# Lightning attention: ScalarE swaps the head halves of four projections in ten

### What does this kernel compute?

```python
def _apply_rope(x, cos, sin):
    x1, x2 = jnp.split(x, 2, axis=-1)
    rot = jnp.concatenate([-x2, x1], axis=-1)
    return x * cos + rot * sin

q = (x @ Wq.T).reshape(b, s, NH, HD).transpose(0, 2, 1, 3)     # NH 16, HD 64
k = (x @ Wk.T).reshape(b, s, NKV, HD).transpose(0, 2, 1, 3)    # NKV 4
q = _apply_rope(q, cos, sin)
k = _apply_rope(k, cos, sin)
...
out = _lightning_attn(q, k, v, _slopes(NH), CHUNK)             # chunks of 128, a state carried over
```

### What was edited?

Projections 1, 3, 5 and 7 of each ten are made once on TensorE. ScalarE then copies each 32-row quarter of the PSUM bank into the neighbouring quarter's rows of a new buffer in SBUF, four copies of 32x512, and VectorE multiplies that buffer by the sine instead of a second bank. These projections use banks 6 and 7 in turn; projection 5 waits until projection 1 has been multiplied, 7 until 3. The other six are as before, on banks 4 and 5 (projection 9 on 6 and 7), with their wait for projection p - 2. VectorE keeps its order 0, 1, 2, ... ScalarE's copy for the previous norm is issued between the swaps of 5 and 7. Elsewhere two semaphores of the layer before (sums and differences, both raised by GpSimd in one order) are merged into one, with counts that stand for the same instructions.

```diff
-            act.wait_ge(net["p_diffs"], t + 1)
+            act.wait_ge(net["p_sums_diffs"], 2 * t + 2)
...
-            dve.wait_ge(net["p_sums"], t + 1)
+            dve.wait_ge(net["p_sums_diffs"], t + 1 + min(t, self.WHOLE))
...
-                           in1=bc(self.top[:, PH:PC, :], 2, PTOP), op=ALU.add).then_inc(net["p_sums"], 1)
+                           in1=bc(self.top[:, PH:PC, :], 2, PTOP), op=ALU.add).then_inc(net["p_sums_diffs"], 1)
-                           op=ALU.subtract).then_inc(net["p_diffs"], 1)
+                           op=ALU.subtract).then_inc(net["p_sums_diffs"], 1)
...
 
 
     ORDER = (8, 9, 0, 1, 2, 3, 4, 5, 6, 7)
+    SWAPS = (1, 3, 5, 7)
     STATS, APPLY, FORTH, TURN = 1, 3, 6, 8
 
     def __init__(self, net):
...
         self.s = a.take(4, GW)
         self.o = a.take(8, GW)
         self.state = a.take(2, 8, P)
+        self.swapped = a.take(2, GW)
 
     def pe(self, pe):
 
...
             for p, c in enumerate(self.ORDER):
                 i = 10 * g + p
                 w, wr = (self.wq[:, c, :], self.wqr[:, c, :]) if c < 8 else (self.wk[:, c - 8, :], self.wkr[:, c - 8, :])
-                if i >= 2:
-                    pe.wait_ge(net["l_rotated"], i - 1)
                 if p == 1:
                     pe.wait_ge(net["l_vk_copied"], 2 * g + 1)
-                pe.matmul(bank[4 + 2 * (p % 2)], w, xg, start=True, stop=True)
-                pe.matmul(bank[5 + 2 * (p % 2)], wr, xg, start=True, stop=True).then_inc(net["l_qk"], 1)
+                if p in self.SWAPS:
+                    if p >= 5:
+                        pe.wait_ge(net["l_rotated"], i - 3)
+                    pe.matmul(bank[self.swap_bank(p)], w, xg, start=True, stop=True).then_inc(net["l_qk"], 1)
+                else:
+                    if i >= 2:
+                        pe.wait_ge(net["l_rotated"], i - 1)
+                    pe.matmul(bank[4 + 2 * (p % 2)], w, xg, start=True, stop=True)
+                    pe.matmul(bank[5 + 2 * (p % 2)], wr, xg, start=True, stop=True).then_inc(net["l_qk"], 1)
                 if p == 0:
                     net.norm_pe_back(pe, n - 1)
                 if p == self.FORTH:
...
             act.wait_ge(net["l_v"], g + 1)
             act.activation(self.v.rearrange("p a b -> p (a b)"), net.pairs[3][:, :], ACT.Copy) \
                .then_inc(net["l_vk_copied"], 1)
-            net.norm_act(act, LN[2] + g - 1)
+            for p in self.SWAPS:
+                if p == self.FORTH + 1:
+                    net.norm_act(act, LN[2] + g - 1)
+                self.swap(act, g, p)
             act.wait_ge(net["l_kt"], g + 1)
             act.activation(self.ktok.rearrange("p a b -> p (a b)"), net.pairs[1][:, :], ACT.Copy) \
                .then_inc(net["l_vk_copied"], 1)
...
                 if p == self.APPLY:
                     net.norm_dve_apply(dve, LN[2] + g - 1)
                 i = 10 * g + p
-                b = 4 + 2 * (p % 2)
-                dve.wait_ge(net["l_qk"], i + 1)
+                if p in self.SWAPS:
+                    dve.wait_ge(net["l_swapped"], len(self.SWAPS) * g + self.SWAPS.index(p) + 1)
+                    straight, swapped = net.bank[self.swap_bank(p)], self.swapped[:, p // 2 % 2, :]
+                else:
+                    dve.wait_ge(net["l_qk"], i + 1)
+                    straight, swapped = net.bank[4 + 2 * (p % 2)], net.bank[5 + 2 * (p % 2)]
                 dst = self.q[:, c, :] if c < 8 else self.k[:, c - 8, :]
-                dve.tensor_tensor(out=dst, in0=net.bank[b], in1=self.cos[:, pos:pos + GW], op=ALU.mult)
+                dve.tensor_tensor(out=dst, in0=straight, in1=self.cos[:, pos:pos + GW], op=ALU.mult)
                 if i >= 2:
                     dve.wait_ge(net["l_summed"], i - 1)
-                dve.tensor_tensor(out=self.turned[:, p % 2, :], in0=net.bank[b + 1], in1=self.sin[:, pos:pos + GW],
+                dve.tensor_tensor(out=self.turned[:, p % 2, :], in0=swapped, in1=self.sin[:, pos:pos + GW],
                                   op=ALU.mult).then_inc(net["l_rotated"], 1)
             for k in range(GT):
                 t = g * GT + k
...
                                       in1=self.decay[:, kv * 4:kv * 4 + 4, :].rearrange("p a b -> p (a b)"),
                                       op=ALU.mult).then_inc(net["l_decayed"], 1)
                 self.update_add(dve, ch, t)
+
+    def swap_bank(self, p):
+
+        return 6 + p // 2 % 2
+
+    def swap(self, act, g, p):
+
+        net = self.net
+        i = 10 * g + p
+        act.wait_ge(net["l_qk"], i + 1)
+        if p >= 5:
+            act.wait_ge(net["l_rotated"], i - 3)
+        for quarter in range(4):
+            rows, swapped = slice(32 * quarter, 32 * quarter + 32), slice(32 * (quarter ^ 1), 32 * (quarter ^ 1) + 32)
+            ins = act.activation(self.swapped[swapped, p // 2 % 2, :], net.bank[self.swap_bank(p)][rows, :], ACT.Copy)
+        ins.then_inc(net["l_swapped"], 1)
 
     def update_fade(self, dve, ch, t):
```

### Where does the old version spend its time?

One profiled execution on the slowest core, in us unless ns is written; L12 is line 12 of the kernel. 1 busy time (PEld: TensorE's weight loads), 2 busy tenths in 40 slices (PEclk: granted clock), 3 DMA queues, 4 the chain that ended last, 5 costly groups with the idle time before them and its releaser, 6 DMA issues.

```text
span 909.2 us, 11658 instructions; the slowest of 8 cores (902.1 to 909.2 us)
## 1 busy us (share of the span) xinstructions
PE 807.0 (89%) x4024; PEld 414.8 (46%) x4052; DVE 566.4 (62%) x1706; ACT 323.5 (36%) x668; POOL 295.6 (33%) x231
## 2 busy tenths in 40 slices
PE   6889888888978989889999998887899989999876
PEld 3456456665755434344433333343343344444343
DVE  1776789999986664752342356567888433632566
ACT  2344524443320111013243362353455653323222
POOL 0002367777763771841000500201000013434320
PEclk9999999999999999999999999989999979999988
DMA  8200600000000600003000042143012000000200
GB/s 231 81 1 17 187 1 1 1 1 2 1 1 1 199 0 1 0 1 120 1 0 1 4 82 28 24 75 60 1 56 104 1 1 1 0 1 0 92 1 6
DMA packets 16628, 31.56 MB, mean 35 GB/s; under 512 B 4926, under 2 KB 13486, under 8 KB 15150
## 3 DMA queue, kind: packets, MB, share of 16 engines
q1 hardware_dynamic: 15802, 30.72, 12.4%
q0 software_dynamic: 768, 0.10, 0.1%
HBM read 28.91 MB, written 1.70 MB: 34 GB/s over the span
## 4 chain that ended last, share of the span: by engine, by line
PE 61%; DVE 22%; issue 8%; POOL 4%; ACT 3%; DMA 1%; POOLq 0%; SPq 0%; DVEq 0%; ACTq 0%
PE banks L1511 7%; PE banks L1526 5%; DVE work L937 4%; PE banks L2310 4%; DVE late_weights L2151 3%; PE banks L2311 3%; PE banks L1947 3%; PE banks L2354 3%; PE banks L1925 3%; PE banks L1906 3%; PE banks L649 2%; PE banks L635 2%; PE banks L1158 2%; PE banks L674 2%; PE banks L1122 2%
## 5 line engine op out<-in xcount | busy, mean ns | idle before, releaser
L1030 POOL TENSOR_TENSOR work<-work 128x1024 f32<-128x1024 f32 x62 | 120.1, 1968 | 53.6 <-DVE work L1008 40.2
L2151 DVE TENSOR_REDUCE late_weights<-banks 128x1 f32<-128x512 f32 (+3 forms) x192 | 94.9, 550 | 17.4 <-PE banks L1908 14.2
L1973 ACT ACTIVATE work<-banks 128x1024 f32<-128x1024 f32 (+3 forms) x96 | 73.6, 809 | 60.6 <-PE banks L1927 45.7
L937 DVE SCALAR_TENSOR_TENSOR work<-banks,work 128x1024 f32<-128x1024 f32 x64 | 76.5, 1213 | 14.6 <-PE banks L715 7.6
L1577 ACT ACTIVATE work<-banks,expert_weights 128x512 f32<-128x512 f32 x68 | 46.2, 686 | 91.7 <-PE banks L1511 91.7
L243 POOL TENSOR_TENSOR rstd<-variance_eps,constants 128x4 f32<-128x4 f32 (+1 forms) x17 | 16.9, 995 | 181.5 <-DVE variance_eps L227 181.4
L1511 PE MATMUL banks<-xT,expert_weights 128*128 128x512 f32 x136 | 74.3, 630 | 1.3 <-ACT work L1577 1.3
L2275 POOL DMA_DIRECT2D work<-late_weights x24 | 12.6, 531 | 180.3 <-DVE late_weights L2148 140.0
L649 PE MATMUL banks<-constants,work 128*128 128x128 f32 x512 | 68.2, 278 | 3.2 <-DVE expert_weights L951 3.1
L649 PEld LDWEIGHTS banks<-constants,work 128*128 128x128 f32 x512 | 60.6, 144 | 17.7 <-issue 7.8
L1906 PE MATMUL banks<-work 96*128 96x512 bf16 (+3 forms) x192 | 58.1, 340 | 6.5 <-DVE late_weights L2176 3.2
(11 more groups left out here) (346 smaller groups left out, 1552.0 us busy)
## 6 DMA issues: line engine op xcount, KB each, us to landing
expert_weights<-in_e_w SPq DMA_DIRECT2D x2, 2176.0 KB
late_weights<-in_t_tw SPq DMA_DIRECT2D x1, 2048.0 KB, 9.8
work<-split_q SPq DMA_DIRECT2D x32, 64.0 KB
expert_weights<-in_t_tw SPq DMA_DIRECT2D x1, 2048.0 KB, 7.6
work<-split_k SPq DMA_DIRECT2D x8, 192.0 KB
expert_weights<-in_e_wg SPq DMA_DIRECT2D x1, 1152.0 KB, 7.7
expert_weights<-in_e_wu SPq DMA_DIRECT2D x1, 1152.0 KB, 11.7
expert_weights<-in_e_wd SPq DMA_DIRECT2D x1, 1152.0 KB, 11.7
```

The costliest lines, as they stand in the source:

```text
L937: dve.scalar_tensor_tensor(out=weights, in0=net.pairs[(2, 0)[h % 2]][:, :], scalar=8.0, in1=weights, op0=ALU.is_gt, op1=ALU.mult).then_inc ...
L1030: return engine.tensor_tensor(out=e, in0=bc(fx[:, h, :], 2, PKEYS), in1=bc(ed[:, PH + h, :], 1, PKEYS), op=ALU.mult)
L1973: act.activation(self.e[:, n % 2, 2 * pair:2 * pair + 2, lo:GW], net.pairs[2 + pair][:, :].rearrange("p (q t) -> p q t", q=2)[:, :, lo:GW] ...
L2151: dve.reduce_max(self.m[:, r, 2 * it + half, h:h + 1], bank[:, 0:width], AX.X).then_inc(net["f_unit_read"], 1)
```

### What were the times without the change?

| what | before |
| --- | --- |
| median of 3 runs | 912.48 us (909.42, 912.48, 931.15) |
| the profiled execution, its time | 911.01 us |
| its span, slowest core (core 4) | 909.2 us |
| spans of the eight cores | 902.1 to 909.2 us |
| mean granted TensorE clock of the cores | 0.974 to 0.982 |
| PE / DVE / ACT / POOL busy over the span | 89% / 62% / 36% / 33% |
| stretch 297 to 318 us (projections of group 0): busy PE / DVE / ACT / POOL | 20.85 / 14.85 / 2.65 / 15.31 us, PE clock 1.00 |
| stretch 318 to 368 us: PE busy | 47.02 of 50.00 us, PE clock 1.00 |

### Faster or slower?

The edit cost 0.55% of the run time.

The change makes the kernel 0.55% slower: ratio 1.0055, 95% interval 1.0041 to 1.0069, about 5.0 us on the 911.72 us that 11 runs of the kernel before gave as their median. The changed kernel took 914.12 to 918.77 us in its undisturbed runs (median 915.96).

What follows compares the result with a forecast made beforehand. TensorE was taken as the projections' limit, but its 6.9 us saving was expected to become idle time behind serial swaps, each group ending 0.6 us later, 1.2 us in all: 913.5 us, range 908 to 918 us.

Steps and rivals of the forecast that it cites:

- TensorE's saving of 6.9 us is lost to waits: Projections of both groups: four products fewer a group save TensorE 3.4 us, 6.9 us in all, which turns into idle time.
- The chain: swap 1, multiplications 1 and 2, product 4, swap 5, and so on: Projections of a group: each pair holds a product (0.86 us), a swap (2.1 us) and multiplications, in series.
- A swap takes 2.1 us: ScalarE's four 32x512 copies for one projection: 3 x 0.49 + 0.60 = 2.1 us, with rows, not partitions, taken as free.
- the forecast of 1.2 us for both groups: Net change in the projections: each group ends 0.6 us later, 1.2 us in all.
- the hand steps: Stepping through group 0's projections: projection 9 is multiplied at 319.05 us, against 318.46 us before.
- The gaps' effect on the clock: After each group's projections: gaps let TensorE's clock fall to half for some 10 us, adding about 20 us.
- the strongest way to clearly slower: Whole kernel: TensorE's clock falling to half makes it 933 us; slower by over 2% had chance 0.03.
- Reading the swapped half from SBUF is free: VectorE's multiplications in the projections: no SBUF cost was stated; two multiplications were put at about 1.3 us.
- The merged semaphore costs nothing: Semaphore of the layer before, sums and differences merged: no cost, 0 us.
- The sum: Whole kernel: 1.2 us slower in all, 913.5 us predicted, range 908 to 918 us.
- within 2%: Whole kernel's time against before: chance 0.96 of within 2%, 0.01 of faster and 0.03 of slower by more.

### Why was the prediction right within its range, and short in two terms?

The stretch below runs from the first product of the projections of group 0 to the start of the last sine multiplication of group 1, and a swap is ScalarE's four copies for one projection.

The measured cause of the outcome, 0.55% slower: four copies of 32x512 in series stand between TensorE's product and VectorE's multiplication, VectorE takes the projections in order, and TensorE waits for VectorE. With the changed kernel's copies written to PSUM, one copy of the full bank (rows not swapped) in place of four took the stretch from 81.7 to 77.6 us on cores at full clock. That is 4.1 us, more than the 2.2 us that separate 77.6 from the 79.8 us of the kernel before. That it is VectorE's order which puts the copies in series is read from the kernel's waits; the run with another order met another cost and could not show it.

The ledger of the stretch, from 79.8 us to 83.6 us (mean of eight cores), each term a difference of two kernels:

| term | us | from |
| --- | --- | --- |
| eight products fewer, one copy each, nothing held up | -2.2 | 79.8 to 77.6 |
| four copies in series in place of one | +4.1 | 77.6 to 81.7 |
| swapped half in SBUF in place of PSUM, above all longer copies (2.39 us a swap, not 2.29) | +0.4 | 81.7 to 82.1 |
| TensorE's clock falls behind the gaps | +1.5 | 82.1 to 83.6 |

- *TensorE's saving of 6.9 us is lost to waits.* Right. Ahead of its straight products TensorE waited 8.2 us on the core read, where it had waited 0.3. Even with one short copy into PSUM, only 2.2 of the 6.9 us came back. VectorE's own work then ends last for 8.76 us of group 0 (299.06 to 307.82 us): its multiplications, 0.60 us apart, and what it does for the previous norm.
- *The chain: swap 1, multiplications 1 and 2, product 4, swap 5, and so on.* Right in form. The chain of waits of the changed kernel runs that way in group 0, and in group 1 through swaps 1 and 7.
- *A swap takes 2.1 us.* Mis-sized. It took 2.39 us: ScalarE's copies out of PSUM elsewhere in the kernel followed each other after 0.49 us, these after 0.60. Two swaps of a group were on the chain, so 4 x 0.29 us = 1.2 us were missing, and the forecast of 1.2 us for both groups became 2.3 us on cores at full clock (the hand steps were 0.1 us too long elsewhere). The Trainium skill, "ScalarE: Activation LUTs", section "What ACT_TABLE_LOAD costs", says that back-to-back activations overlap by about 93 ns; the copies of 0.60 us that followed after 0.49 us overlap by 0.11 us and roughly agree with that, and the swaps' copies, 0.59 us long and 0.60 us apart, do not. Why these four did not overlap was not tried.
- *The gaps' effect on the clock.* It stood in the prediction only as the strongest way to clearly slower, with the clock low for some 10 us behind each group's projections, at 20 us. It did happen, on six of eight cores, but inside the projections and for a shorter time, and cost 1.5 us in the mean and up to 3.5 us (85.6 less 82.1). After a 2.08 us gap the clock stood at a mean of 0.57 for 4 us. Filling the gaps with products that nobody needs kept it at 1.00 and brought all eight cores to 82.1 or 82.2 us, which shows the gaps as its cause. So this term belonged in the sum, small, and not only in the tail. The Trainium skill, "TensorE: Matmul & The Clock Gate", Part 1, puts it that "the default state is throttled, and activity releases the throttle"; the trace agrees in that the clock went back to 1.00 while TensorE was busy, but it fell behind only 7 of 16 such gaps.
- *Reading the swapped half from SBUF is free.* Never said, but assumed in taking 0.60 us for every multiplication. In the change it nearly held: the multiplications that read it took 735 ns in the mean on the core read, in place of 678, and the 0.4 us that PSUM gives the stretch are what shorter copies give. It costs far more if the copy comes early: with one copy into SBUF these multiplications took 1127 ns in the mean, and the stretch 80.0 us, where the copy into PSUM gave 681 ns and 77.6 us.
- *The merged semaphore costs nothing.* Right: 905.8 us with it and without it.
- *The sum.* 1.0 us slower than the median of before was forecast (913.5 us, where 912.48 and 1.2 make 913.7), 5.0 us was measured; the range of 908 to 918 us held the 915.96 us that the ratio rests on. The direction and "within 2%" were right, the size about four times too small; the range held the time by its width, as its sum was short. Of the 4.0 us between them, 1.1 us is the swap's length, and 1.5 us the clock. About 1.4 us stays open: in the profiled executions the part behind Lightning took 490.2 us against 488.4 us, and it also varied between kernels that differ only in Lightning (488.5 to 491.1 us), so it cannot be laid on the change.

### What carries over to other kernels?

Work taken from the busiest engine and given to one with room pays only if the new step is off the loop that lets the busiest engine go on; write the loop down (product, copy, multiplication, release of the bank) and add up its durations before counting what is saved. Here a helper's work of 2.3 to 2.4 us a projection, in place of 0.6 us, cost 4.1 us against a gain of 2.2 us. The loop can also be loosened; not tried was to give the even projections, which share one pair of banks, the two PSUM banks that stay unused. And price the gaps that a lighter load opens on TensorE: behind a gap of 2.08 us it ran for some 4 us at close to half its clock.

### What did the runs show of the hardware?

- A VectorE tensor_tensor of 128x512 with both inputs in SBUF takes 0.68 us when GpSimd is idle and up to 1.75 us when a GpSimd tensor_tensor is under way: in the case shown it ended 0.55 us after GpSimd's instruction (315.51 and 314.96 us). With one input in PSUM it took 0.68 us, 0.69 at most, with GpSimd at work or not. The Trainium skill, "SBUF — State Buffer", section "Who interferes with whom", says that a tensor_tensor with both inputs in SBUF contends with GpSimd's reads, and that the lock is exclusive; by that rule the excess is the wait for the end of GpSimd's instruction, and the case shown agrees.
- Moving that operand to PSUM removed the delay. In the changed kernel, where the multiplication waits for a late copy and GpSimd is mostly idle by then, little of it is left: 691 to 762 ns in the mean by core. Where VectorE took the even projections first it was worst: 1389 ns in the mean and 89.2 to 90.4 us for the stretch.
- In one execution TensorE's clock fell behind 7 of 16 gaps of 2.08 us, on six of eight cores; on five of the six the same gap in the other group left it at 1.00. Behind a gap of 3.97 us it stood at 0.50 for the next 5 us on the core read.
- Four ScalarE copies of 32x512 take nearly as long as four of 128x512 would if they did not overlap: 588 ns each, 0.60 us apart, where one of 128x512 took 597 ns. Into PSUM it is 564 ns, 0.57 us apart, against 582 ns. A quarter of the rows saves 9 to 18 ns.
